# A GRU message-passing layer on one core: turning state and node parts by DMA instead of on TensorE

### What does this kernel compute?

```python
def _L0_gnn_ref(x, adj, weight, w_ih, w_hh, b_ih, b_hh):
    A = (adj != 0).astype(x.dtype)
    h = x
    for i in range(3):
        m = jnp.einsum('bnd,de->bne', h, weight[i])
        aggr = jnp.einsum('bst,bsd->btd', A, m)
        h = _gru_cell(aggr, h, w_ih, w_hh, b_ih, b_hh)   # r, z: sigmoid; n = tanh(i_n + r * h_n)
    return h                                             # h' = (1 - z) * n + z * h

h = jnp.maximum(_layernorm(x, axis=-1), 0.0)
x = x + _L0_gnn_ref(h, adj, weight, w_ih, w_hh, b_ih, b_hh)      # x: (64, 128, 128), f32
```

### What was edited?

State parts of layers 1 and 2 are turned as f16 parts, by a transposing DMA from `state16` to `nodes16`, two (high and low) per item, issued on SP as soon as each part is there; the parts of the normalised input go from `nodes16` to `state16` in the same way. TensorE keeps only the turn of the last layer's result. ScalarE and VectorE no longer copy the parts out of PSUM, and GpSimd makes the f32 state of layer 1 as the sum of the two turned parts. The freed bank is a second one for the z gate. On ScalarE the copy of the aggregate comes ahead of the z gate. VectorE normalises with `inv_std` as a broadcast second operand, also for groups 2 and 3 of the first batch, which GpSimd did. Inputs are loaded batch by batch: batch 1 from ScalarE's queue during the setup, batches 2 and 3 from SP at step 8 of batches 0 and 1, instead of all at the start.

```diff
+LOAD_AT = 8
+POOL_NORMED = 2
...
-        ps_r, ps_z, ps_hn = psum("ps_r"), psum("ps_z"), psum("ps_hn")
+        ps_r, ps_hn = psum("ps_r"), psum("ps_hn")
+        ps_z = [psum("ps_z0"), psum("ps_z1")]
-        ps_u, ps_turn, ps_turn0 = psum("ps_u"), psum("ps_turn"), psum("ps_turn0")
+        ps_u, ps_turn = psum("ps_u"), psum("ps_turn")
...
+        s_parts0 = [[sem(f"s_parts0_{c}{j}") for j in range(BATCH)] for c in ("hi", "lo")]
+        s_nodes = [[sem(f"s_nodes_{c}{j}") for j in range(BATCH)] for c in ("hi", "lo")]
...
+        def load(eng, batch):
...
+            for half in range(2):
+                first = batch * BATCH * GPG + half * (2 * GPG)
+                cols, src = bass.ds(first * P, 2 * N), bass.ds(first, 2 * GPG)
+                eng.dma_start(x_all[:, cols].rearrange("p (g d) -> p g d", d=P), x_src[:, src, :]).then_inc(s_x, 16)
+                eng.dma_start(adj_int[:, cols].rearrange("p (g d) -> p g d", d=P), adj_src[:, src, :]).then_inc(s_adj, 16)
...
+            def next_load(q):
+                sp.wait_ge(s_x, (q + 1) * 2 * 16)
+                sp.wait_ge(s_adj, (q + 1) * 2 * 16)
+                load(sp, q + 2)
+            def flip(dst, src, done):
+                sp.dma_start_transpose(dst.rearrange("p (b n) -> p b n", n=P), src).then_inc(done, 16)
+            def parts0(group, j):
+                sp.wait_ge(s_nodes0, group + 1)
+                for c in (0, 1):
+                    flip(state16[:, 0, j, c, :], nodes16[:, 0, j, c, :], s_parts0[c][j])
+            def nodes(it):
+                sp.wait_ge(s_hi[it.layer - 1], it.group + 1)
+                flip(nodes16[:, 1, it.j, 0, :], state16[:, 1, it.j, 0, :], s_nodes[0][it.j])
+                sp.wait_ge(s_lo[it.layer - 1], it.group + 1)
+                flip(nodes16[:, 1, it.j, 1, :], state16[:, 1, it.j, 1, :], s_nodes[1][it.j])
+            def store(it):
+                sp.wait_ge(s_taken, it.group + 1)
+                sp.dma_start(out_dst[:, bass.ds(it.group * GPG, GPG), :],
+                             x_all[:, group_columns(it.group)].rearrange("p (g d) -> p g d", d=P)).then_inc(s_store, 16)
+            def step(st, q, prepare):
+                _, _, b2, b3 = st.back
+                if b2 is not None and b2.layer < LAYERS:
+                    nodes(b2)
+                if b3 is not None and b3.layer == LAYERS:
+                    store(b3)
+                if prepare and st.m in TURN0_AT:
+                    parts0((q + 1) * BATCH + TURN0_AT[st.m], TURN0_AT[st.m])
+                if st.first_turned is not None:
+                    parts0(st.first_turned, st.first_turned)
+                if st.m == LOAD_AT and q + 2 < batches:
+                    next_load(q)
+            setup()
+            for j in range(FIRST):
+                parts0(j, j)
+            for m in range(LAG):
+                step(Step(0, m), 0, False)
+            for q in range(batches):
+                last = ITEMS - 1 if q == batches - 1 else None
+                for m in range(LAG, ITEMS + LAG):
+                    step(Step(q, m, last=last), q, last is None)
             sp.wait_ge(s_store, groups * 16)
...
                 else:
-                    pe.wait_ge(s_taken[it.layer - 2], it.group + 1)
+                    for c in (0, 1):
+                        pe.wait_ge(s_nodes[c][it.j], (it.batch * (LAYERS - 1) + it.layer - 1) * 16)
...
                 if it.layer == 1:
-                    pe.wait_ge(s_parts0, it.group + 1)
+                    for c in (0, 1):
+                        pe.wait_ge(s_parts0[c][it.j], (it.batch + 1) * 16)
                 else:
                     pe.wait_ge(s_lo[it.layer - 2], it.group + 1)
...
             def hidden_part_z(it, first_use):
                 hi, lo = (state16[:, source(it), it.j, c, :] for c in (0, 1))
-                wait_before(pe, s_z, it.n)
+                wait_before(pe, s_z, it.n - 1)
-                product(ps_z, Z, WHH, hi, lo, True, False)
+                product(ps_z[it.parity], Z, WHH, hi, lo, True, False)
...
-            def turn(it, st):
+            def turn(it):
                 pe.wait_ge(s_state, it.n + 1)
-                before = st.back[3]
-                if before is not None:
-                    pe.wait_ge(s_taken[before.layer - 1], before.group + 1)
+                wait_before(pe, s_taken, it.group)
...
-            def turn_normed(group, j):
-                pe.wait_ge(s_normed, (group + 1) * GPG)
-                wait_before(pe, s_parts0, group)
-                wait_before(pe, s_state0, group)
-                for b in range(GPG):
-                    cols = slice(b * P, (b + 1) * P)
-                    m = pe.transpose(ps_turn0[:, cols], normed[:, j, cols], ident[:, :])
-                m.then_inc(s_turn0, 1)
             def step(st, q, prepare):
                 it, b1, b2, _ = st.back
...
                     input_part_n(b1)
                 if it is not None:
                     hidden_part_n(it, first_use)
-                if prepare and st.m in TURN0_AT:
-                    turn_normed((q + 1) * BATCH + TURN0_AT[st.m], TURN0_AT[st.m])
-                if st.first_turned is not None:
-                    turn_normed(st.first_turned, st.first_turned)
+                if b2 is not None and b2.layer == LAYERS:
+                    turn(b2)
                 if it is not None:
                     input_part_r(it)
-                if b2 is not None:
-                    turn(b2, st)
-                if it is not None:
                     input_part_z(it)
...
                 for j in range(FIRST):
                     nodes0_hi(j, j)
-                    parts0_hi(j, j)
-                for g, bank in enumerate((ps_r, ps_z, ps_turn)):
+                load(act, 1)
+                for g, bank in enumerate((ps_r, ps_z[0], ps_turn)):
...
-            def nodes_hi(it):
-                act.wait_ge(s_turn, it.n + 1)
-                act.activation(nodes16[:, 1, it.j, 0, :], ps_turn[:, :], ACT.Copy).then_inc(s_nodes_hi[it.layer - 1], 1)
...
-            def parts0_hi(group, j):
-                act.wait_ge(s_turn0, group + 1)
-                act.activation(state16[:, 0, j, 0, :], ps_turn0[:, :], ACT.Relu).then_inc(s_parts0_hi, 1)
-            def state0(group, j):
-                act.wait_ge(s_parts0, group + 1)
-                act.activation(state[:, 0, j, :], ps_turn0[:, :], ACT.Relu).then_inc(s_state0, 1)
             def step(st, q, prepare):
                 it, b1, b2, _ = st.back
+                if it is not None:
+                    u_hi(it)
                 if b1 is not None:
                     gate_z(b1)
-                if it is not None:
-                    u_hi(it)
-                if prepare and st.m in TURN0_AT:
-                    nodes0_hi((q + 1) * BATCH + TURN0_AT[st.m], TURN0_AT[st.m])
-                if st.first_turned is not None:
-                    nodes0_hi(st.first_turned, st.first_turned)
                 if b2 is not None and b2.layer < LAYERS:
                     state_hi(b2)
                 if b1 is not None:
                     gate_n(b1)
                 if prepare and st.m in TURN0_AT:
-                    parts0_hi((q + 1) * BATCH + TURN0_AT[st.m], TURN0_AT[st.m])
+                    nodes0_hi((q + 1) * BATCH + TURN0_AT[st.m], TURN0_AT[st.m])
                 if st.first_turned is not None:
-                    parts0_hi(st.first_turned, st.first_turned)
-                if prepare and st.m - 1 in TURN0_AT:
-                    state0((q + 1) * BATCH + TURN0_AT[st.m - 1], TURN0_AT[st.m - 1])
+                    nodes0_hi(st.first_turned, st.first_turned)
                 if it is not None:
                     gate_r(it)
-                if b2 is not None and b2.layer < LAYERS:
-                    nodes_hi(b2)
-                if st.first_turned is not None:
-                    state0(st.first_turned, st.first_turned)
...
+            def normalise(group, j):
+                dve.wait_ge(s_inv, group + 1)
+                dve.wait_ge(s_neg, group + 1)
+                for b in range(GPG):
+                    dve.scalar_tensor_tensor(out=normed[:, j, b * P:(b + 1) * P],
+                                             in0=x_all[:, bass.ds(group * N + b * P, P)],
+                                             scalar=neg_mean[:, j, b:b + 1],
+                                             in1=inv_std[:, j, b:b + 1].to_broadcast([P, P]),
+                                             op0=ALU.add, op1=ALU.mult).then_inc(s_normed, 1)
...
-            def parts0_lo(group, j):
-                dve.wait_ge(s_parts0_hi, group + 1)
-                dve.scalar_tensor_tensor(out=state16[:, 0, j, 1, :], in0=ps_turn0[:, :], scalar=0.0,
-                                         in1=state16[:, 0, j, 0, :], op0=ALU.max,
-                                         op1=ALU.subtract).then_inc(s_parts0, 1)
...
-            def nodes_lo(it):
-                dve.wait_ge(s_nodes_hi[it.layer - 1], it.group + 1)
```

(96 more changed lines are left out.)

15 lines of the change are left out of this document (1 added, 14 removed).

### Where does the old version spend its time?

How to read it: one execution, slowest core, us unless ns; L and a number is a source line. 1 busy time by engine, 2 the same in 40 slices (tenths; PEclk the granted TensorE clock), 3 DMA queues, 4 the chain that set the end, 5 groups by cost and what they waited for, 6 DMA issues and landing times.

```text
span 272.8 us, 5058 instructions
## 1 busy us (share of the span) xinstructions
PE 252.4 (93%) x1531; PEld 136.9 (50%) x1531; DVE 224.6 (82%) x514; ACT 194.7 (71%) x313; POOL 124.8 (46%) x121
## 2 busy tenths in 40 slices
PE   2788699999999999999999999899999999999981
PEld 1364255545555555445455555455455555555531
DVE  0998558999898978999998978999998966676763
ACT  2346577978867787978866778889766788687650
POOL 4638536365533265464623355563613444536230
PEclk9979889999999999999999999999999999999996
DMA  7976555000002110000002110000002110000013
GB/s 199 291 187 180 156 154 154 4 1 1 2 0 67 51 38 0 0 0 0 0 0 77 38 38 0 0 0 0 0 0 76 38 38 2 2 0 2 0 42 112
DMA packets 26092, 13.33 MB, mean 49 GB/s; under 512 B 682, under 2 KB 26032, under 8 KB 26080
## 3 DMA queue, kind: packets, MB, share of 16 engines
q1 hardware_dynamic: 25552, 12.78, 17.3%
q0 software_dynamic: 128, 0.20, 0.3%
q10 hardware_dynamic: 400, 0.20, 0.2%
HBM read 8.98 MB, written 4.19 MB: 48 GB/s over the span
## 4 chain that ended last, share of the span: by engine, by line
PE 69%; DVE 13%; issue 6%; POOL 5%; ACT 3%; DMA 1%; DVEq 0%; ACTq 0%; POOLq 0%
PE ps_turn L350 6%; PE ps_z L249 6%; PE ps_z L251 6%; PE ps_z L250 6%; PE ps_r L251 6%; PE ps_r L250 6%; PE ps_r L249 6%; PE ps_in L338 4%; PE ps_in L340 4%; PE ps_in L339 4%; POOL normed L239 3%; PE ps_hn L249 3%; PE ps_hn L251 3%; PE ps_hn L250 3%; PE ps_u L296 3%
## 5 line engine op out<-in xcount | busy, mean ns | idle before, releaser
L689 POOL TENSOR_TENSOR kept<-z_sb,state 128x512 f32<-128x512 f32 x48 | 61.0, 1272 | 93.5 <-ACT z_sb L418 88.6
L433 ACT ACTIVATE ps_in<-ps_in,biases,back_scale 128x512 f32<-128x512 f32 x48 | 36.1, 752 | 33.4 <-PE ps_in L340 33.0
L586 DVE SCALAR_TENSOR_TENSOR fresh<-z_sb,ps_in 128x512 f32<-128x512 f32 x48 | 32.8, 683 | 17.6 <-ACT ps_in L433 17.6
L426 ACT ACTIVATE r_sb<-ps_r,gate_bias,back_scale 128x512 f32<-128x512 f32 x48 | 37.5, 781 | 12.6 <-PE ps_r L251 11.4
L572 DVE SCALAR_TENSOR_TENSOR u<-ps_u,u 128x512 f16<-128x512 f32 x48 | 32.9, 685 | 15.3 <-ACT u L438 15.3
L418 ACT ACTIVATE z_sb<-ps_z,gate_bias,back_scale 128x512 f32<-128x512 f32 x48 | 37.4, 780 | 4.3 <-PE ps_z L251 4.3
L694 POOL TENSOR_TENSOR state<-state 128x512 f16<-128x512 f32 x32 | 37.3, 1166 | 1.7 <-ACT state L442 1.7
L594 DVE SCALAR_TENSOR_TENSOR state<-fresh,kept 128x512 f32<-128x512 f32 x48 | 34.1, 710 | 3.3 <-POOL kept L689 1.7
L681 POOL TENSOR_TENSOR inv_std<-var_eps,half_neg 128x4 f32<-128x4 f32 x16 | 16.5, 1033 | 44.2 <-DVE var_eps L553 44.2
L579 DVE SCALAR_TENSOR_TENSOR ps_in<-ps_hn,bhn_scaled,r_sb 128x512 f32<-128x512 f32 x48 | 36.1, 751 | 0.1
L350 PE MATMUL ps_turn<-ident,state 128*128 128x128 f32 x192 | 29.3, 276 | 2.6 <-DVE x_all L606 2.6
(11 more groups left out here) (98 smaller groups left out, 545.5 us busy)
## 6 DMA issues: line engine op xcount, KB each, us to landing
out_h<-x_all SPq DMA_DIRECT2D x16, 256.0 KB, 2.3
x_all<-in_x SPq DMA_DIRECT2D x6, 512.0 KB, 3.9
adj_int<-in_adj SPq DMA_DIRECT2D x6, 512.0 KB, 5.1
x_all<-in_x SPq DMA_DIRECT2D x4, 256.0 KB, 6.0
adj_int<-in_adj SPq DMA_DIRECT2D x4, 256.0 KB, 5.8
wih_rows<-in_L_gnn_w_ih ACTq DMA_DIRECT2D x1, 192.0 KB, 4.0
wl_rows<-in_L_gnn_weight SPq DMA_DIRECT2D x1, 192.0 KB, 3.6
w_rows<-in_L_gnn_w_hh POOLq DMA_DIRECT2D x1, 192.0 KB, 5.4
```

Source lines behind the costliest of these rows:

```text
L426: act.activation(r_sb[:, :], ps_r[:, :], ACT.Sigmoid, bias=gate_bias[:, R:R + 1], scale=back_scale[:, R:R + 1]).then_inc(s_r, 1)
L433: act.activation(bank[:, :], bank[:, :], ACT.Tanh, bias=biases[:, NN:NN + 1], scale=back_scale[:, NN:NN + 1]).then_inc(s_tanh, 1)
L689: pool.tensor_tensor(kept[:, it.parity, :], z_sb[:, it.parity, :], state[:, source(it), it.j, :], ALU.mult).then_inc(s_kept, 1)
```

### How fast was the old version?

| | before |
|---|---|
| median of three runs | 275.48 us (275.15 to 275.5) |
| the profiled execution: time, span | 274.65 us, 272.8 us |
| TensorE matmul busy (share of the span) | 252.4 us (93%) |
| TensorE weight loads, which overlap | 136.9 us (50%) |
| VectorE busy | 224.6 us (82%) |
| ScalarE busy | 194.7 us (71%) |
| GpSimd busy | 124.8 us (46%) |
| matmuls | 1531 |

### What was expected?

The prediction took TensorE's work per step to bound the kernel; -21 off TensorE, +2.5 start, +4 loads, +2.5 formerly hidden waits gave -12 from 275.5 us, hence 263 us, range 251 to 284.

### Faster or slower?

Slower: a run takes 2.5% more time than it did.

The changed kernel took 281.11 us (279.85 to 281.72) beside 275.31 us before on the same chip: a ratio of 1.0246, 95% interval 1.0202 to 1.029. It is slower. The profiled execution has a span of 279.2 us.

What follows compares the result with a forecast made beforehand.

Steps and rivals of the forecast that it cites:

- the 21 us to be taken off TensorE: Transposes of 32 state turns (layers 1 and 2) and 16 normed turns leave TensorE: 48 x 0.44 = 21 us.
- TensorE bounds a step: From step 3 on TensorE works almost back to back at full granted clock, 4.79 us between two aggregations.
- a turn is worth 0.44 us: The four transposes of a state part hold TensorE from 123.80 to 124.24, 0.44 us.
- neither VectorE nor ScalarE should become the limit: Both lose copies out of PSUM; at 82% and 71% busy neither should limit, though slack per step shrinks.
- put at 2 to 3 us: At the start the first products wait for a DMA turn, about 2 to 3 us in all.
- The turn fits in steady state: Between state and aggregation, 6.3 us shrinking to some 5 was expected to hold the added DMA turn.
- Loads in front of a turn cost 2 us twice: 2 MB loads on the same queue ahead of a turn may cost 2 us twice.
- The way given for a slower kernel: Pair landing of about 6 us sets 32 steps, 1.2 us over 4.79 each: some 307 us; slower 0.24.

### Why was the prediction wrong?

The prediction was 263 us (251 to 284) and faster; the kernel became slower, 281.1 us against 275.3 us. That this lies inside the range is luck: the gain that was forecast did not come. Two things made it so. The start, up to the fifth of the 48 items (item 4), grew by 9.4 us, because the turns of the first batch, and the orders of the queues in which they wait, stand on the path of a pipeline that is still empty; with these turns alone put back on TensorE the kernel took 273.9 us, as fast as before, and with the turns left to the DMA but two orders changed, 274.2 us. And of the 21 us to be taken off TensorE only some 3 us arrived behind the start: 0.2 us in the 36 steps in which the next batch is prepared, 2.8 us in the steps after them. In the 36 prepared steps VectorE, held by GpSimd, sets the pace: with most of one of GpSimd's instructions left out they took 7 us less, of the 20 us by which they miss TensorE's own work.

**The bounding engine.** That TensorE bounds a step and that a turn is worth 0.44 us was right: in the 7 steps that prepare nothing the step fell from 4.79 to 4.36 us. That neither VectorE nor ScalarE should become the limit is the step that failed. It was argued from shares of busy time over the span, 82% and 71%; in the 36 prepared steps VectorE was busy for 91% of the time already (164.9 of 182.2 us), in the seven below for 94%. Seven such steps (items 16 to 23) in both kernels, first before, then after: length, then busy time of PE, PEld, DVE, ACT, POOL:

```profile
103.69:139.96 36.27, 35.52 (x223) 19.05 (x222) 34.18 (x83) 29.62 (x49) 18.62 (x16) 1.00 0.00 0
```

```profile
112.68:149.79 37.11, 32.33 (x187) 15.39 (x186) 33.15 (x71) 24.85 (x38) 21.64 (x18) 1.00 0.53 117
```

TensorE has 3.2 us less to do and the stretch is 0.8 us longer. VectorE lost its copies out of PSUM and is still busy for 33.15 of 37.11 us: over all 36 steps the copies taken off it were 36 of 0.68 us, some 24 us, but its busy time fell by 4 us only, from 164.9 to 160.8 us. What it waits for in that stretch is 3.5 us in all, 3.3 of them for ScalarE's node part, and TensorE in turn waits for VectorE (the waits of that stretch, us in total, times, longest):

```profile
DVE nodes L562 <- ACT nodes L460: 3.3, 2, 1.7
```

```profile
PE ps_in L370 <- DVE ps_in L575: 4.5, 7, 1.2
```

**Why VectorE stayed full.** Its preparation, which before fell into gaps of GpSimd's, now runs while GpSimd reads SBUF, and is held. In the changed kernel (timeline, GpSimd and VectorE):

```profile
111.11 1.16 POOL L683 TENSOR_TENSOR state<-state 128x512 f16<-128x512 f32 x1
...
111.53 1.02 DVE L529 TENSOR_SCALAR adj_one<-adj_int  x1
...
114.75 1.26 POOL L678 TENSOR_TENSOR kept<-z_sb,state 128x512 f32<-128x512 f32 x1 [0.54 <-ACT z_sb L432]
...
115.61 2.24 DVE L553 SCALAR_TENSOR_TENSOR normed<-x_all,neg_mean,inv_std 128x128 f32<-128x128 f32 x4
...
115.97 1.20 POOL L683 TENSOR_TENSOR state<-state 128x512 f16<-128x512 f32 x1
```

The adjacency took 1.02 us (0.42 us before) and these four normalises 2.24 us. Before, every such set of four took 1.10 or 1.11 us; in the change the sets took 1.40 to 3.04 us, 28.3 us instead of 13.3 us over the 36 steps. Already the kernel before shows that it is GpSimd and not the DMA's traffic, and that not every instruction is held. In the stretch above from 103.69 us, in which the DMA engines were idle (share 0.00), VectorE's low node part of a normalised group, with two inputs from SBUF, took 1.47 us beside GpSimd's low part (122.22 to 123.38 us), and 0.67 us at 112.33 us; four statistics, with one input from SBUF, took 0.85 us beside GpSimd, no longer than elsewhere:

```profile
111.16 1.16 POOL L694 TENSOR_TENSOR state<-state 128x512 f16<-128x512 f32 x1 [0.25 <-ACT state L442]
...
111.55 0.85 DVE L543 BATCH_NORM_STATS2 stats<-x_all 128x6 f32 x4
...
122.46 1.47 DVE L559 SCALAR_TENSOR_TENSOR nodes<-normed,nodes 128x512 f16<-128x512 f32 x1
```

What it costs was tried in three runs. With GpSimd's low part cut to 16 of 512 columns the 36 steps fell by 7 us, from 182.0 to 174.9 us, and the sets of normalises from 28.3 to 20.4 us; the low part is then also turned earlier, but TensorE's matmuls had waited only 1.2 us in all for such turns. With VectorE's own statistics and normalise cut to 16 of 128 columns the steps fell by only 3.2 us, which is what had been expected if the orders on ScalarE and SP held them; but four normalises of 16 columns still took 2.35 us beside GpSimd, so that little of VectorE's time went. With the preparation moved behind the new state the kernel took 292.8 us or more: the sets were held for a little less in sum, but one of 3.96 us stood straight ahead of the work that TensorE waits for. The order on ScalarE has a smaller part: with the copy of the next group's node part put ahead of the tanh, the steps fell by 2.2 us. The Trainium skill, page "SBUF — State Buffer", section "SBUF: two separate sides", states that VectorE and GpSimd share one pair of SBUF ports under an exclusive lock, held for a whole instruction, which a VectorE instruction takes in a two-port mode, or with two SBUF inputs against a GpSimd instruction that reads SBUF. The traces agree for two SBUF inputs: 2.24 us with the broadcast operand. The form with two scalars was held just as well, 2.12 us; that it runs in a two-port mode would fit, but no run here shows the mode.

**The node turns alone bring the collision.** The kernel before with only the node turns given to the DMA, orders and normalise untouched, took 276.4 us beside 273.8 us: the last steps gained the same 0.43 us, while three of the four sets of normalises of a batch rose from 1.10 to some 2.1 us and the 36 prepared steps from 182.2 to 187.4 us. Whether it is the shorter step or the copies now missing on VectorE and ScalarE that moves the normalises beside GpSimd was not separated.

**The start.** It was put at 2 to 3 us and is 9.4 us: this term was mis-sized, because each turn was counted once, by its landing. The turn of the first group landed 6.8 us after its issue, among the loads. TensorE, busy for 0.6 us from 10 to 14 us, had by then a granted clock of 0.50 (1.2 GHz), and the matmuls behind the turn start 0.43 us apart from 22.5 to 26.3 us, 0.215 us apart later. The same returns behind the next two waits (granted clock 0.50 from 38 to 40 and from 48 to 50 us); an estimate from the starts of all such matmuls is 5.1 us (24 of them up to item 4), beside 1.9 us (9) in the kernel before. How much of it lies on the path was not separated. Then a ring closed: the stalled matmul holds the tanh, the tanh holds the next group's node part on ScalarE, that one VectorE's low part, and SP issues the next turn behind the turns of an older item. Timeline of the change:

```profile
15.27 8.17 SPq L231 DMA_TRANSPOSE state<-nodes  x3
...
22.52 0.59 PE L281 MATMUL ps_r<-state,w_hi 128*128 128x512 f16 x1 [4.13 <-DMA state<-nodes]
...
40.64 1.19 SPq L231 DMA_TRANSPOSE nodes<-state  x1
...
40.87 0.75 ACT L447 ACTIVATE ps_in<-ps_in,biases,back_scale 128x512 f32<-128x512 f32 x1 [5.11 <-PE ps_in L372]
...
42.20 0.69 DVE L562 SCALAR_TENSOR_TENSOR nodes<-normed,nodes 128x512 f16<-128x512 f32 x1 [5.30 <-ACT nodes L460]
...
42.91 2.50 SPq L231 DMA_TRANSPOSE state<-nodes  x2
...
46.79 0.38 PE L281 MATMUL ps_r<-state,w_hi 128*128 128x512 f16 x1 [2.98 <-DMA state<-nodes]
```

With the node part moved ahead of the tanh alone, item 4 still started at 51.5 us, not 52.4 us, as SP's order held the turn back; with SP's order turned too, at 47.1 us, and the kernel took 274.2 us. Without any DMA turn in the first batch item 4 started at 46.3 us, so that 5.3 of the 6.1 us which these turns cost are those of the orders and not of a bare turn. The 3.3 us that remain beside the kernel before stay open.

**What else was said.** The turn fits in steady state: right, it landed in 2.4 us at the median, and TensorE's matmuls waited 1.2 us in all for node turns. Loads in front of a turn cost 2 us twice: right in kind. A turn behind them landed after 6.1 us. The steps at that place took 7.25 and 6.29 us in the first two batches, beside 5.83 us in the third, which has no load; with GpSimd's low part cut, so that less else hides them, 8.25 and 7.00 us beside 4.94 us. The way given for a slower kernel, a pair of turns of 6 us that sets the steps, was not what happened: SP issues a turn in 1.19 us.

**What stays open.** Even with the small low part the prepared steps are 13 us above TensorE's own work. Some 6.5 us of these stand behind the loads: two steps there took 14.5 and 11.8 us in the batches with a load, 9.9 us in the one without, and TensorE's matmuls waited 5.1 us for the turns behind the loads. How the rest divides was not measured; the other GpSimd instructions still hold VectorE there, and VectorE still waits for ScalarE's node part. The cut of the ring together with less work on GpSimd was not tried.

### What carries over to other kernels?

Work taken off the bounding engine pays only in the steps where the next engine has room, so read the second engine in the stretch at issue and not over the span, and ask with whom its instructions will overlap once the change has moved them: here the gain of 0.43 us a step came in full where VectorE had no other work, and not at all where it had. A transfer that is hidden in steady state is bare in the first items: follow the first pass through every in-order queue, the issuing queue too, before pricing it at one landing each.

### What did the runs show of the hardware?

- A transposing DMA of 128x512 f16 from SBUF to SBUF held SP for 1.19 us to issue and landed after 2.4 us; beside the loads at the start it took 6.8 us, behind the loads of a later batch 6.1 us.
- Four VectorE instructions of 16 columns took 2.35 us beside two of GpSimd's, as long as four of 128 columns (2.24 us); alone, the four of 128 columns take 1.10 us.
- Four VectorE statistics with one input from SBUF took 0.85 us beside GpSimd, no longer than without it.
- The scalar form with one SBUF tensor as input was held by GpSimd just as the form with two (2.12 and 2.24 us).
